# Epsilon as a third statistics triple, residual sums tile by tile, scores up earlier, and a first step from a two-step projection

### Which function is being tuned?

```python
x = x + deformable_conv(group_norm(x), offset_w, offset_b, dcn_weight)   # 3 x 3 taps, bilinear samples
t = x.reshape(4, 256, 64)
t = t + attention_block(layer_norm(t), ...)   # 8 heads of 32, norms, gated feed-forward
t = t + lstm_like(layer_norm(t), ...)

# attention_block(x)
y  = softmax(q @ k.T * 32 ** -0.5) @ v @ w_out.T + b_out
x1 = layernorm(y + x, ln1_g, ln1_b)
ff = (gelu(y @ w1.T) * (y @ wv.T)) @ w2.T
return layernorm(ff + x1, ln2_g, ln2_b)

# lstm_like, one of 256 steps; h and c start at zero
i = sigmoid(xi_t + h @ V_i);  g = tanh(xg_t + h @ V_c);  o = sigmoid(xo_t + h @ V_o)
c = h * c + i * g
h = o * tanh(c)
```

### What does the change do?

- The statistics tiles get a third triple (0, 0, n x eps) behind the two that the statistics instruction writes, so that the variance of the aggregate contains eps, and the additions of eps on GpSimd go.
- The sums of the residuals with their bias vectors are made one tile at a time, those of a later tile at its place 16.
- In the first tile, scores 6 and 7 are issued ahead of the transpositions of units 4 to 7 and have banks of their own, and the transposed probabilities of units 5 and 7 another bank; the scalar engine takes exponentials 5 to 7 ahead of the copies of units 4 to 7.
- The last image's heads are copied by one instruction in place of two; some fills go or get smaller.
- The first step is taken from the projection of two steps' columns without an H part (H is zero); the rest of the projection follows behind the first gates.

```diff
--- before.py
+++ after.py
@@ -48,6 +48,7 @@
 VALUES_AT = (6, 9)
 SLOTS = 2 * BATCH
 TURNS = 3
+SOON = 2
 UNIT_RING = 4
 
 
@@ -56,6 +57,7 @@
 EXP_SHIFT = 20.0
 HEADS = (11, 19)
 FIRST_TILE_FROM = 18
+RESIDUALS = 16
 PROJECT = 18
 SUMMED = 21
 WIDEN = 20
@@ -134,7 +136,7 @@
         OB = CW[0:OFFS2, CW_OB:CW_OB + 1]
 
 
-        gstat = sb("gstat", [P, 2, 6])
+        gstat = sb("gstat", [P, 2, 9])
         gmv = sb("gmv", [P, 2, 2])
         gsq = sb("gsq", [P, 2, 1])
         gme = sb("gme", [P, 2, 2])
@@ -152,7 +154,7 @@
         T0F = sb("T0F", [C, B, N])
 
         T0 = sb("T0", [P, NT, C])
-        st0 = sb("st0", [P, B, HALVES, 6])
+        st0 = sb("st0", [P, B, HALVES, 9])
         mv0 = sb("mv0", [P, B, HALVES, 2])
         rs0 = sb("rs0", [P, B, HALVES])
         T0T = sb("T0T", [P, B, HALVES, C])
@@ -175,7 +177,7 @@
         X1 = sb("X1", [P, C])
         GE = sb("GE", [P, FT, P])
         FF = sb("FF", [P, FT, P])
-        st = sb("st", [P, 3, 6])
+        st = sb("st", [P, 3, 9])
         mv = sb("mv", [P, 3, 2])
         rs = sb("rs", [P, 3, 1])
         half_neg = sb("half_neg", [P, NT])
@@ -204,7 +206,7 @@
         b_c0, b_c1, b_cs, b_s0, b_s1, b_et, b_pv, b_t = banks
         b_cell = [b_c0, b_c1]
         b_s = [b_s0, b_s1]
-        b_s_first = [b_s1, b_c1, b_et]
+        b_s_first = [b_s1, b_c1, b_et, b_s1, b_c1, b_s0, b_pv, b_t]
         b_et_first, b_pv_first, b_pv_last = b_cs, b_c0, b_et
 
         CS = b_cs[C:P, 0:3 * B].rearrange("p (b q) -> p b q", q=3)
@@ -214,8 +216,8 @@
 
         ld_x, ld_x1, ld_cw, ld_dw, ld_aw, ld_lw, ld_k, ld_v, zeroed, fb_zero, cs_zero = (sem(n) for n in (
             "ld_x", "ld_x1", "ld_cw", "ld_dw", "ld_aw", "ld_lw", "ld_k", "ld_v", "zeroed", "fb_zero", "cs_zero"))
+        eps_set = sem("eps_set")
         v_link = sem("v_link")
-        p_link = sem("p_link")
         gn_sent, gn_avg, gn_var, gn_rs, xn_done, xc_done = (sem(n) for n in (
             "gn_sent", "gn_avg", "gn_var", "gn_rs", "xn_done", "xc_done"))
         om_mm, om_low, om_sb, omt_done, mask_act, dist, hat_abs, hat_act = (sem(n) for n in (
@@ -235,7 +237,6 @@
         centred, x1_done = sem("centred"), sem("x1_done")
         s_neg, gated = sem("s_neg"), sem("gated")
         st_done = sem("st_done")
-        tp_link = sem("tp_link")
         lw_done, ig_mm, o_mm, gates, o_gate, u_done, cell, tanh_c, h_done = (sem(n) for n in (
             "lw_done", "ig_mm", "o_mm", "gates", "o_gate", "u_done", "cell", "tanh_c", "h_done"))
         out_mm, out_add, stored = (sem(n) for n in ("out_mm", "out_add", "stored"))
@@ -279,7 +280,11 @@
 
         def score_bank(m, u):
 
-            return b_s[u % 2] if m else b_s_first[u % 3]
+            return b_s[u % 2] if m else b_s_first[u]
+
+        def turned_bank(m, u):
+
+            return (b_et if m else b_s1 if u in (5, 7) else b_et_first)[:, 0:N]
 
         def sum_of(m, u):
 
@@ -321,11 +326,6 @@
 
         @block.gpsimd
         def _(pool):
-            def link(ins, n=[0]):
-                n[0] += 1
-                ins.then_inc(p_link, 1)
-                pool.wait_ge(p_link, n[0])
-
             nc.gpsimd.memset(XN[:], 0.0).then_inc(zeroed, 1)
             nc.gpsimd.memset(half_neg[:], -0.5).then_inc(zeroed, 1)
             nc.gpsimd.memset(H[:], 0.0).then_inc(zeroed, 1)
@@ -334,8 +334,8 @@
             nc.gpsimd.memset(SU[:], 1.0).then_inc(zeroed, 1)
             nc.gpsimd.memset(AY[:], 0.0).then_inc(zeroed, 1)
 
+            pool.wait_ge(zeroed, 7)
             pool.wait_ge(gn_var, 1)
-            link(nc.gpsimd.tensor_scalar(gvar[:], gvar[:], GN_EPS, None, ALU.add))
             nc.gpsimd.tensor_tensor(grs[:, :, 0], gvar[:, :, 0], half_neg[:, 0:2], ALU.pow).then_inc(gn_rs, 1)
 
 
@@ -348,24 +348,21 @@
 
             def first_root(b):
                 pool.wait_ge(ln0_mv, b + 1)
-                link(nc.gpsimd.tensor_scalar(rs0[:, b, :], mv0[:, b, :, 1], LN_EPS, None, ALU.add))
-                nc.gpsimd.tensor_tensor(rs0[:, b, :], rs0[:, b, :], half_neg[:, 0:HALVES], ALU.pow).then_inc(ln0_rs, 1)
-
-            def residuals():
-                pool.wait_ge(ld_v, 16)
-                pool.wait_ge(y_moved, 16 * B * P // TT)
-                nc.gpsimd.tensor_tensor(YB[:], Y[:], VEC[:, VEC_BO:VEC_BO + 1, :].to_broadcast([P, NT, C]),
-                                        ALU.add).then_inc(yb_done, 1)
-                pool.wait_ge(t0_moved, 16 * B * P // TT)
-                nc.gpsimd.tensor_tensor(TB[:], T0[:], VEC[:, VEC_B2:VEC_B2 + 1, :].to_broadcast([P, NT, C]),
-                                        ALU.add).then_inc(yb_done, 1)
+                nc.gpsimd.tensor_tensor(rs0[:, b, :], mv0[:, b, :, 1], half_neg[:, 0:HALVES], ALU.pow).then_inc(ln0_rs, 1)
+
+            def residuals(m):
+                if m == 0:
+                    pool.wait_ge(ld_v, 16)
+                    pool.wait_ge(y_moved, 16 * B * P // TT)
+                nc.gpsimd.tensor_tensor(YB[:, m, :], Y[:, m, :], VEC[:, VEC_BO, :], ALU.add).then_inc(yb_done, 1)
+                if m == 0:
+                    pool.wait_ge(t0_moved, 16 * B * P // TT)
+                nc.gpsimd.tensor_tensor(TB[:, m, :], T0[:, m, :], VEC[:, VEC_B2, :], ALU.add).then_inc(yb_done, 1)
 
             def inverse_root(m, j):
                 i = 3 * m + j + 1
                 pool.wait_ge(t_mv, i)
-                nc.gpsimd.tensor_scalar(rs[:, j, :], mv[:, j, 1:2], LN_EPS, None, ALU.add).then_inc(tp_link, 1)
-                pool.wait_ge(tp_link, i)
-                nc.gpsimd.tensor_tensor(rs[:, j, :], rs[:, j, :], half_neg[:, 0:1], ALU.pow).then_inc(t_rs, 1)
+                nc.gpsimd.tensor_tensor(rs[:, j, :], mv[:, j, 1:2], half_neg[:, 0:1], ALU.pow).then_inc(t_rs, 1)
 
             def normalised(m, u):
                 i = NU * m + u
@@ -378,9 +375,11 @@
                 first_root(b)
             for u in range(NU - 2):
                 normalised(0, u)
-            residuals()
+            residuals(0)
             for g in EVERY:
                 for m, o in at(g):
+                    if m > 0 and o == RESIDUALS:
+                        residuals(m)
                     if m > 0 and o in SUM_AT:
                         normalised(m, SUM_AT.index(o))
                     if o in AGGR:
@@ -536,8 +535,10 @@
                     pe.wait_ge(at_sb, len(GROUPS))
                 elif i == 2:
                     pe.wait_ge(t0f_done, 2 * B)
+                elif m == 0 and i <= 4:
+                    pe.wait_ge(e_inv, i - 2)
                 elif m == 0:
-                    pe.wait_ge(e_inv, i - 2)
+                    pe.wait_ge((q_done, v_sb, v_sb)[i - 5], (B, 2 * B, 2 * B)[i - 5])
                 else:
                     pe.wait_ge(e_inv, i - 1)
                 for h in range(HPG):
@@ -549,6 +550,9 @@
                 i = NU * m + u
                 if m >= 1 and u == 0:
                     pe.wait_ge(q_done, queries_ready(m))
+                elif m == 0 and i >= 5:
+                    pe.wait_ge(et_sb, i - 1)
+                    pe.wait_ge(e_inv, 4)
                 elif i >= 1:
                     pe.wait_ge(et_sb, i)
                 if m == 0 and u >= NU - 2:
@@ -556,7 +560,7 @@
                 else:
                     pe.wait_ge(e_norm, normalised_on_pool(i + 1))
                 for h in range(HALVES):
-                    mm = nc.tensor.transpose((b_et if m else b_et_first)[:, P * h:P * (h + 1)],
+                    mm = nc.tensor.transpose(turned_bank(m, u)[:, P * h:P * (h + 1)],
                                              E[:, i % UNIT_RING, P * h:P * (h + 1)], ident)
                 mm.then_inc(et_mm, 1)
 
@@ -618,15 +622,16 @@
             scores(0, 4)
             turn_probs(0, 2)
             weigh(0, 1)
-            for u in range(5, NU):
-                scores(0, u)
-                turn_probs(0, u - 2)
-                weigh(0, u - 3)
-            for u in (NU - 2, NU - 1):
-                fill(COLS_EARLY, b_x)
+            scores(0, 5)
+            turn_probs(0, 3)
+            weigh(0, 2)
+            scores(0, 6)
+            scores(0, 7)
+            for u in range(4, NU):
+                if u >= NU - 2:
+                    fill(COLS_EARLY, b_x)
                 turn_probs(0, u)
                 weigh(0, u - 1)
-            fill(COLS_EARLY, b_x)
             weigh(0, NU - 1)
 
             def project_turned(m, hg):
@@ -680,6 +685,11 @@
                 nc.tensor.transpose(b_t[:, 0:C], H[0:C, r, :].rearrange("p s b -> p (s b)"), ident[0:C, 0:C]
                                     ).then_inc(out_mm, 1)
 
+            def preloaded(m, gate, steps, start):
+                return nc.tensor.matmul(gate_out(m, gate, slice(0, C), slice(B * steps.start, B * steps.stop)),
+                                        UW[:, gate, :], XT[:, m, steps, :].rearrange("p s b -> p (s b)"), start=start,
+                                        stop=True, skip_group_check=True)
+
             def preload(m):
 
                 pe.wait_ge(xt_done, m + 1)
@@ -690,9 +700,17 @@
```

(64 more changed lines are left out.)

### What does the profiler show before the change?

The page is one execution under the profiler, slowest core; times in us unless marked ns, Lnnn a source line. Parts: engine busy times, 40 slices in busy tenths (PEclk is TensorE's granted clock), DMA queues, the critical chain, the costliest instruction groups (busy, mean ns, idle before and its releaser), DMA issues.

```text
span 385.0 us, 15241 instructions
## 1 busy us (share of the span) xinstructions
PE 356.1 (93%) x5839; PEld 195.3 (51%) x5892; DVE 239.5 (62%) x1229; ACT 225.2 (58%) x1073; POOL 62.3 (16%) x139
## 2 busy tenths in 40 slices
PE   8999999898989999999999999998999899888886
PEld 3576665454554456454645554554455454543332
DVE  2398665645756666666666666656675666564443
ACT  2586754615854785477548655864686468534343
POOL 4101102421102120121021111201120212110000
PEclk9999999999999999999999999999999999999999
DMA  7000000000000000000000000000000000000000
GB/s 267 0 2 9 12 12 19 10 2 5 3 4 2 7 3 2 3 7 4 3 3 5 5 2 5 4 4 3 5 4 3 3 7 3 4 2 6 3 2 4
DMA packets 4806, 4.33 MB, mean 11 GB/s; under 512 B 3837, under 2 KB 4286, under 8 KB 4734
## 3 DMA queue, kind: packets, MB, share of 16 engines
q1 hardware_dynamic: 4432, 2.84, 2.5%
q10 hardware_dynamic: 302, 0.52, 0.4%
HBM read 2.57 MB, written 0.26 MB: 7 GB/s over the span
## 4 chain that ended last, share of the span: by engine, by line
PE 63%; DVE 16%; ACT 11%; issue 7%; POOL 1%; DMA 1%; DVEq 0%
PE bank L740 18%; PE bank L395 10%; PE bank L545 8%; DVE bank L1262 6%; DVE H L1272 5%; PE bank L559 5%; ACT bank L911 5%; ACT bank L904 4%; PE bank L462 4%; PE bank L580 3%; PE bank L452 3%; PE bank L423 2%; ACT E L838 2%; PE bank L650 1%; PE bank L693 1%
## 5 line engine op out<-in xcount | busy, mean ns | idle before, releaser
L395 PE MATMUL bank<-FB 128*128 128x512 bf16 (+3 forms) x443 | 129.3, 364 | 9.0 <-issue 7.8
L740 PEld LDWEIGHTS bank<-H,VW 64*32 64x32 f32 x3072 | 52.3, 106 | 105.7 <-DVE H L1272 104.1
L904 ACT ACTIVATE bank<-bank 64x8 f32<-64x8 f32 x256 | 37.6, 147 | 89.2 <-PE bank L740 88.9
L740 PE MATMUL bank<-H,VW 64*32 64x4 f32 x3072 | 74.6, 176 | 12.7 <-DVE H L1272 2.3
L1262 DVE TENSOR_TENSOR_SCAN bank<-bank,SU 64x12 f32<-64x12 f32 x256 | 48.5, 190 | 49.9 <-ACT bank L904 47.7
L1272 DVE SCALAR_TENSOR_TENSOR H<-TO,bank 64x4 f32<-64x4 f32 x256 | 40.8, 159 | 45.2 <-ACT bank L911 35.4
L395 PEld LDWEIGHTS bank<-FB 128*128 128x128 bf16 x496 | 39.1, 98 | 22.3 <-issue 3.6
L374 POOL TENSOR_SCALAR E<-E,rinv 128x256 f32<-128x256 f32 x62 | 29.8, 481 | 124.4 <-DVE rinv L1062 124.4
L911 ACT ACTIVATE bank<-bank 64x4 f32<-64x4 f32 x256 | 38.4, 150 | 16.1
L908 ACT ACTIVATE TO<-bank 64x4 f32<-64x4 f32 x256 | 43.8, 171 | 6.1
L1256 DVE SCALAR_TENSOR_TENSOR SU<-H,bank 64x4 f32<-64x4 f32 x256 | 41.3, 161 | 8.9
(11 more groups left out here) (122 smaller groups left out, 323.4 us busy)
## 6 DMA issues: line engine op xcount, KB each, us to landing
AW<-in_attn_w SPq DMA_DIRECT2D x1, 768.5 KB, 7.5
DW<-in_dcn_w SPq DMA_DIRECT2D x1, 576.0 KB, 6.1
X<-in_x_fm SPq DMA_DIRECT2D x1, 256.0 KB, 2.9
X<-in_x_fm ACTq DMA_DIRECT2D x1, 256.0 KB, 4.6
T<-T0T SPq DMA_DIRECT2D x16, 16.0 KB, 1.8
Y<-YT SPq DMA_DIRECT2D x16, 16.0 KB, 1.8
out_dram<-OUT SPq DMA_DIRECT2D x8, 32.0 KB, 1.5
CW<-in_conv_w SPq DMA_DIRECT2D x1, 243.5 KB, 3.4
```

Of the source, the lines that this page charges most:

```text
L395: nc.tensor.matmul(idle[:, 0:n], FB[:, 0:P], FB[:, 0:n], start=True, stop=True)
L740: mm = nc.tensor.matmul(gate_out(m, gate, r, slice(B * s, B * (s + 1))), VW[0:C, gate, r], H[0:C, (STEPS * m + s - 1) % RING, :], start=Fa ...
L904: nc.scalar.activation(GT[:, :, 1:3].rearrange("p b g -> p g b"), b_cell[m % 2][0:C, 0:2 * P].rearrange("p (g s b) -> p g s b", g=2, b=B)[ ...
```

### What were the times without the change?

| | |
|---|---|
| median of 3 runs | 388.26 us (386.82 to 388.6) |
| the profiled execution | 386.78 us, span 385.0 us |
| busy: PE / PEld / DVE / ACT / POOL | 93% / 51% / 62% / 58% / 16% |
| chain that ended last, by engine | PE 63%, DVE 16%, ACT 11%, issue 7%, POOL 1%, DMA 1% |
| chain by line, the largest | L740 (H part of the gates) 18%, L395 (fill) 10%, L545 (scores) 8% |
| first step's H part on TensorE | at 88.73 us |
| last H written | at 382.32 us |
| TensorE clock in all 40 slices | 9 tenths or more |

### Did it help?

The edit hardly moved the run time (-0.48%).

| | before | after |
|---|---|---|
| median | 388.39 us (386.82 to 388.6) | 385.75 us (385.67 to 386.06) |
| the profiled execution | 386.78 us, span 385.0 us | 385.77 us, span 384.0 us |
| convolution starts (TensorE) | 8.60 us | 9.67 us |
| input of the first tile turned | 87.50 us | 86.79 us |
| first H / second H / last H | 89.65 / 91.02 / 382.32 us | 88.50 / 90.33 / 381.35 us |

The ratio is 0.9952 with a 95% interval of 0.993 to 0.9974. Measured beside each other on another chip, the kernel before took 387.9 us and the kernel after 384.61 us, ratio 0.9916 (0.9897 to 0.9936).

The account below looks back on a forecast made before the run. The 256 serial steps were taken as unshortened, so only their start, at about 88 us, could move: 0.25 + 0.05 + 0.3 + 0.1 + 1.0 - 0.2 = 1.5 us, to 386.8 us, range 385.4 to 388.0.

Parts of the forecast that it names:

- The way to the first input: Queries to turn of the first input: two epsilon additions and five of twelve fills go, turn about 1.0 us earlier.
- First step: Start of recurrence: gates about 0.6 us earlier, but projection rest and three fills make second step's sums 0.2 us later.
- Attention: First tile: last score some 0.9 us earlier, but copies wait behind exponentials and fills; last weighting only 0.3 us earlier.
- one head copy: First tile's attention: one copy of heads in place of two gains 0.1 us.
- Residual sums beside the recurrence: Two GpSimd additions in each of seven later tiles; 0.3 us VectorE hold each would add 4.2 us; little expected.
- Group norm: Ahead of the convolution: epsilon addition and hand-over, 0.32 us, go; filling matmuls end at 8.30, so about 0.25 us kept.
- The root of the last image: Roots of the token norms lie behind queued VectorE work, so they gain only 0.05 us.

### Why was the prediction right on the time and wrong on parts of its sum?

The main cause of the gain is that TensorE turns the first tile's input 1.09 us earlier behind the feed-forward: from the narrowing matmuls (the feed-forward's second weights) to the transposition of the normalised input it took 5.36 us before in three profiles and 4.27 us after in two. Five of twelve fills went from this way, and with them the two epsilon additions on GpSimd that would else have held it. With the old fills put back alone it was 5.36 us again and the kernel took 385.69 us where the kernel after took 384.61 us on the same chip. Next comes the first tile's attention, 0.60 us shorter.

The forecast of 386.8 us was 1.05 us above the measured 385.75 us, which lay in its range (385.4 to 388.0); the forecast gain of 1.5 us was too small. That the time lay in the range was in part luck: in the profiled execution the start-up fills, matmuls on zeros ahead of the convolution, ran slowly to their end and cost 1.12 us. In the second run of the same program they did not, and it took 384.61 us, below the range.

1. **The way to the first input, forecast 1.0 us: measured 1.09 us, by the forecast mechanism.** Before, the norm was ready and the turn stood behind three fills and the scores. The shorter norm does its part only with those fills gone: with the epsilon additions put back alone the way took 4.72 us, with the fills put back alone 5.36 us.

2. **First step, forecast a loss of 0.2 us: as a comparison of before and after a miss, as a mechanism right.** The first step now takes its gates from two steps' columns of the projection, the rest of which follows. From the turn of the input to the second H both kernels took 3.5 us. The gates came earlier, but the rest of the projection (0.62 us) and three fills (0.82 us) stand on TensorE ahead of the second step's sums. With the old first step put back alone this way took 3.31 us: against it the new first step loses 0.23 us. The loss does not show between before and after because the kernel before lost as much elsewhere, by luck: its second H came 1.37 us after the first, where the kernel after with the old first step has 1.14 us, because a reciprocal ahead of H on VectorE began 0.25 us late, for no wait that the profile shows.

3. **Attention, forecast 0.3 us from the new order and 0.1 us from one head copy: the stage gained 0.60 us.** The last weighting came 0.73 us earlier in the stage, not 0.3 us; only two of the four last pairs of transposition and weighting have a fill ahead of them, not each pair as the forecast had it. The term that was left out is the residual sums: two long GpSimd sums (1.3 us each) stood beside the last normalisation on VectorE, which took 0.98 us; beside the short sums it takes 0.35 us. With the long sums put back alone the last two normalisations took 1.24 and 1.17 us and this stage 12.95 us against 12.27. The two changes need each other: to the last weighting the new order gains 0.32 us with the short sums, which is the forecast number, but 0.05 us with the long ones, so the number came out right under a condition that the forecast did not name. The head copy shows no gain: from the last weighting to the projection it was 0.67 us before and 0.79 or 0.80 us in all eight profiles with one copy. By the code, the projection of the first group had needed only the first of two short copies; no run put the two copies back alone. The Trainium skill, "SBUF — State Buffer", section "Who interferes with whom", states that VectorE and GpSimd share one pair of ports to their memory, which one instruction holds to its end, and that a VectorE scalar operation in its fast form can need it. By that rule, the trace agrees: the normalisation that began at 76.15 in the kernel before ended at 77.13, behind the 1.31 us sum that ended at 76.98; with the long sums put back, the two normalisations ended 0.14 and 0.16 us behind a sum.

4. **Residual sums beside the recurrence, the strongest way to slower (4.2 us): it did not happen.** The 254 steps from the second H took 291.30, 291.72 and 291.69 us before and 291.02 and 291.06 after; with the sums taken out of the recurrence again, 291.21 us.

5. **Group norm, forecast 0.25 us.** Where the fills were equally short (1.89 us), statistics to convolution took 4.71 us before and 4.54 us after: 0.17 us. Where they were slow, the norm was ready first and the addition was worth nothing. The root of the last image, forecast 0.05 us, gave 0.13 us.

With equally fast start-up fills the terms add up to 0.17 + 0.13 + 0.60 + 1.09 - 0.01 = 1.98 us ahead of the second H. The recurrence adds 0.28 us between profiles of the same pace. Most of that, about 0.24 us, is that the kernel before has more steps that are longer than the regular ones, two of them of 1.35 us in all three profiles, written at 306.79 and 327.48 us in the first, where the kernel after takes 1.14 us. The forecast had nothing for this, since no regular step was to change; what makes these steps long was not isolated. The sum is 2.26 us, or about 2.7 us where the kernel before ran at the slower pace; the two profiled executions with equally short fills, the one before at the slower pace, took 387.23 and 384.65 us, 2.58 us apart. That it is also near the 2.64 us of the two medians is no proof: in that comparison the profiled execution after had the slow fills, which the sum leaves out, and the median before contains executions near 388.5 us, none of which was traced.

The two first profiles differed by 1.0 us only, because in the one after the start-up fills ran at 0.43 us per 512 columns to their end and the convolution began at 9.67 us. A second profile of the same program had them at 0.21 us each and the convolution at 8.55 us, and its time was 384.6 us.

### What carries over to other kernels?

A shorter chain on one engine pays only when the engine that takes its result is free: look at what stands ahead of the consumer in its own queue, fillers above all, and shorten both. A long GpSimd operation can stretch a VectorE operation beside it: making the two sums ahead of the recurrence small was worth 0.68 us of the stage, more than the reordering (0.32 us) that it made possible. Work that is moved off the first step lands ahead of the second; taking the filler there away at the same time is the next thing to try, and no run here tried it. Before a sum of stages is set against a difference of totals, look whether the executions compared had the same start-up and the same pace.

### What did the runs show of the hardware?

- The rate of TensorE at the start of a program is not a property of the program. The same eight fills of 512 columns took 3.57 us (0.43 us each, the pace of 1.2 GHz) in one execution of the kernel after and 1.89 us (0.21 us each, that of 2.4 GHz) in another, with the input there at the same time; the change of rate fell at about 7.0 us in the first profile before, ahead of 5.7 us in the second profile after and not before 9 us in the first. The profile shows a granted clock of 1.00 all the while, so at the start the pace of the matmuls tells more than that column. The Trainium skill, "TensorE: Matmul & The Clock Gate", Part 1, says that the moment at which matmuls pass from slow to fast varies by half a microsecond from run to run; the profiles agree that it moves, but here by more than 3 us.
- Longer waits of TensorE may cost twice. With the long residual sums beside the new attention order TensorE was busy for 6.30 us from 72 to 80 us, after for 6.60 us, and the granted clock of the next 5 us was 0.66; the stretch from the output projection to the narrowing matmuls took 1.34 us longer than after. That the waits brought the clock down is not shown: the kernel before was busy for 6.37 us in the same stretch and kept a granted clock of 1.00, and four of the ten executions with the long sums kept 0.999 or more.
- The pace of the recurrence went with the chip, not with the kernel: its regular steps took 1.1394 to 1.1396 us on average in four programs on one chip and 1.1375 to 1.1377 us in four programs on another, one profile of each, which is 0.4 us over the whole recurrence. The unchanged kernel before had 1.1376, 1.1395 and 1.1393 us in three profiles.
- Some steps are long at places that belong to the program. In two steps of the kernel before the VectorE instruction that writes H began 0.39 us behind the start of the activation it needs, where 0.18 us is usual, at the same places in all three profiles:

```profile
306.40 0.15 ACT L911 ACTIVATE bank<-bank 64x4 f32<-64x4 f32 x1
306.79 0.16 DVE L1272 SCALAR_TENSOR_TENSOR H<-TO,bank 64x4 f32<-64x4 f32 x1 [0.43 <-ACT bank L911]
```

  The kernel after had none of over 1.3 us in the recurrence, but with only the epsilon of the group norm, ahead of the convolution, put back it had three, at other places (1.44, 1.36 and 1.35 us). So an edit far away can move them, and 0.2 us per such step is to be looked for before a small difference is put down to the edited work. What makes them was not isolated.
